# Projections woven between pairs of heads, and softmax denominators inverted by exp(-ln(d)) with a Newton step, in a two-layer cross-attention kernel

## The diff under test

The query projection of layer 1, the output projection and the query projection of layer 0 are cut into halves of three matmuls and placed between pairs of heads. `centre_x` moves from behind layer 1's first maxima to behind `turn_max`. ScalarE computes exp(-ln(d)) of the denominators, and VectorE makes one Newton step and the product with it, in place of VectorE's reciprocal and product. Tables are loaded by `preload_act_table_set`, with Ln and Exp in one set. The order of VectorE's and ScalarE's work in a step is altered.

```diff
-            def q0(t, m):
...
+            def q0_half(t, m, k):
+                if m == 0 and k == 0:
+                    pe.wait_ge(wl_ready, W_ORDER["wq0"])
+                    wait(pe, x_split, t.count(2, 2))
+                if k == 0:
+                    wait(pe, c0_copied, t.count(KC, m + 1 - KC))
+                last = product_half(psA[:, m, :], wq0_hi[:, k, m * P:(m + 1) * P], wq0_lo[:, k, m * P:(m + 1) * P],
+                                    x_hi[:, k, :], x_lo[:, k, :], k == 0, k == KC - 1)
...
             def attention(l, t, tn, tx, ty, tv, to):
-                for p in range(PPC + 1):
-                    scores_pair(l, t, p)
+                if l == 0:
+                    scores_pair(0, t, 0)
+                    scores_pair(0, t, 1)
+                    if ty is not None:
+                        q1_half(ty, 0, 0, tx)
+                    scores_pair(0, t, 2)
+                    scores_pair(0, t, 3)
+                    if ty is not None:
+                        q1_half(ty, 0, 1, tx)
+                    scores_pair(0, t, 4)
+                else:
+                    scores_pair(1, t, 0)
+                    if tx is not None:
+                        out_proj_half(tx, 0, 0)
+                    scores_pair(1, t, 1)
+                    if tx is not None:
+                        out_proj_half(tx, 0, 1)
+                    scores_pair(1, t, 2)
+                    if tx is not None:
+                        out_proj_half(tx, 1, 0)
+                    scores_pair(1, t, 3)
+                    if tx is not None:
+                        out_proj_half(tx, 1, 1)
+                    scores_pair(1, t, 4)
...
                 values(l, t, 0)
-                for p in range(PPC + 1, PAIRS):
-                    scores_pair(l, t, p)
-
+                scores_pair(l, t, 5)
+                if l == 1 and tn is not None:
+                    q0_half(tn, 0, 0)
+                scores_pair(l, t, 6)
                 if l == 0 and ty is not None:
-                    q1(ty, 0, tx)
+                    q1_half(ty, 1, 0, tx)
                 if l == 1 and tn is not None:
-                    q0(tn, 0)
+                    q0_half(tn, 0, 1)
+                scores_pair(l, t, 7)
+                if l == 0 and ty is not None:
+                    q1_half(ty, 1, 1, tx)
+                if l == 1 and tn is not None:
+                    q0_half(tn, 1, 0)
...
                 values(l, t, 1)
...
# TensorE's step
-                    if i == 0:
-                        if first:
-                            folds(0)
-                        centre_x(tx, ty)
+                    if i == 0 and first:
+                        folds(0)
                 if ty is not None:
                     turn_max(1, ty, tx, ty)
+                centre_x(tx, ty)
                 if tv is not None:
                     w1(tv, FG - 2, tx, ty)
                     w1(tv, FG - 1, tx, ty)
-                out_proj(tx)
...
# ScalarE
+            def reciprocals(l, t, c, tx):
+                src = psP if c == 0 else psF
+                wait(act, pv_ready[l], t.count(PAIRS, PPC * (c + 1)))
...
+                act.activation(rden[:], src[:, 1, :], ACT.Ln).then_inc(ln_ready[l], 1)
+                act.wait_ge(ln_ready[l], t.count(KC, c + 1))
+                act.activation(rinv[:], rden[:], ACT.Exp, scale=-1.0).then_inc(rinv_ready[l], 1)
...
                 for p in range(PAIRS):
-                    if tx is not None:
-                        exponential(0, tx, p, tx)
-                    if p == PPC - 1 and ty is not None:
-                        normal_hi(0, ty)
-                    if p == PPC - 1 and tv is not None:
+                    exponential(0, tx, p, tx)
+                    if p == PPC:
+                        reciprocals(0, tx, 0, tx)
+                    if p == PAIRS - 2 and tv is not None:
                         normal_hi(1, tv)
+                if ty is not None:
+                    queries(1, ty)
+                reciprocals(0, tx, 1, tx)
...
-                    if p == PPC - 1 and tx is not None:
-                        for m in range(KC):
-                            copy_sum(m)
...
+                    if p == PPC - 1:
+                        copy_sum(0)
+                    if p == PPC:
+                        copy_sum(1)
+                        if ty is not None:
+                            reciprocals(1, ty, 0, tx)
+                act.wait_ge(c0_copied, tx.count(KC, KC))
...
                 if tn is not None:
-                    queries(0, tn)
+                    queries(0, tn, (0,))
+                if ty is not None:
+                    reciprocals(1, ty, 1, tx)
+                if tn is not None:
+                    queries(0, tn, range(1, KC))
...
# VectorE
-            def normalise(l, t):
-
-                for c in range(KC):
+            def normalise(l, t, cs=range(KC)):
+
+                for c in cs:
                     src = psP if c == 0 else psF
-                    wait(dve, pv_ready[l], t.count(PAIRS, PPC * (c + 1)))
-                    if c > 0:
-                        dve.wait_ge(att_ready[l], t.count(KC, c))
-                    dve.reciprocal(rden[:], src[:, 1, :]).then_inc(rden_ready[l], 1)
-                    dve.wait_ge(rden_ready[l], t.count(KC, c + 1))
-                    dve.tensor_tensor(att[:, c, :], src[:, 0, :], rden[:], ALU.mult).then_inc(att_ready[l], 1)
+                    wait(dve, rinv_ready[l], t.count(KC, c + 1))
+                    dve.tensor_tensor(rden[:], src[:, 1, :], rinv[:], ALU.mult).then_inc(refined[l], 1)
+                    dve.wait_ge(refined[l], t.count(2 * KC, 2 * c + 1))
+                    dve.scalar_tensor_tensor(rden[:], rden[:], 2.0, rinv[:], ALU.subtract, ALU.mult).then_inc(refined[l], 1)
+                    dve.wait_ge(refined[l], t.count(2 * KC, 2 * c + 2))
+                    dve.scalar_tensor_tensor(att[:, c, :], src[:, 0, :], -1.0, rden[:], ALU.mult, ALU.mult).then_inc(att_ready[l], 1)
```

More of the change, by code:

```diff
@@ L174, in build @@
         mx = [sb(f"mx{l}", [P, SUB, H]) for l in range(2)]
-        rden = sb("rden", [P, TOK])
+        rden, rinv = sb("rden", [P, TOK]), sb("rinv", [P, TOK])
         att = sb("att", [P, KC, TOK])
@@ L267, in build @@
         pv_ready = [sem(f"pv{l}_ready") for l in range(2)]
-        rden_ready = [sem(f"rden{l}_ready") for l in range(2)]
+        ln_ready = [sem(f"ln{l}_ready") for l in range(2)]
+        rinv_ready = [sem(f"rinv{l}_ready") for l in range(2)]
+        refined = [sem(f"refined{l}") for l in range(2)]
         att_ready = [sem(f"att{l}_ready") for l in range(2)]
@@ L272, in build @@
         c0_copied = sem("c0_copied")
-        warmed = {m: sem("warmed_" + m) for m in ("exp0", "exp1", "gelu", "sqrt")}
         z1_ready = sem("z1_ready")
@@ L460, in split3, with product_half @@
                 return last
+            def product_half(out, w_hi, w_lo, a_hi, a_lo, start, stop):
+                pe.matmul(out, w_hi, a_hi, start=start, stop=False)
+                pe.matmul(out, w_hi, a_lo, start=False, stop=False)
+                return pe.matmul(out, w_lo, a_hi, start=False, stop=stop)
             def chunks(t, m=None):
@@ L517, in folds, with q0, q1_half @@
                 last.then_inc(kv_ready, 1)
-            def q0(t, m):
-                if m == 0:
+            def q0_half(t, m, k):
+                if m == 0 and k == 0:
                     pe.wait_ge(wl_ready, W_ORDER["wq0"])
                     wait(pe, x_split, t.count(2, 2))
[L524 to L529, removed]
+                if k == 0:
+                    wait(pe, c0_copied, t.count(KC, m + 1 - KC))
+                last = product_half(psA[:, m, :], wq0_hi[:, k, m * P:(m + 1) * P], wq0_lo[:, k, m * P:(m + 1) * P],
+                                    x_hi[:, k, :], x_lo[:, k, :], k == 0, k == KC - 1)
+                if k == KC - 1:
+                    last.then_inc(q_ready[0], 1)
+            def q0(t, m):
+                for k in range(KC):
+                    q0_half(t, m, k)
+            def q1_half(t, m, k, tx):
+                if m == 0 and k == 0:
                     pe.wait_ge(wl_ready, W_ORDER["wq1"])
@@ L533, in q1 @@
                         wait(pe, q_lo_ready[0], tx.count(KC, KC))
-                split3(psA[:, m, :], chunks(wq1_hi, m), chunks(wq1_lo, m), chunks(n_hi[0]), chunks(n_lo[0]),
-                       True, True).then_inc(q_ready[1], 1)
+                last = product_half(psA[:, m, :], wq1_hi[:, k, m * P:(m + 1) * P], wq1_lo[:, k, m * P:(m + 1) * P],
+                                    n_hi[0][:, k, :], n_lo[0][:, k, :], k == 0, k == KC - 1)
+                if k == KC - 1:
+                    last.then_inc(q_ready[1], 1)
+            def q1(t, m, tx):
+                for k in range(KC):
+                    q1_half(t, m, k, tx)
             def centre_x(t, ty):
@@ L611, in values, with out_proj_half @@
                               start=True, stop=True).then_inc(pv_ready[l], 1)
```

(132 more changed lines are left out.)

6 lines of the change are left out of this document (removed).

## The computation

```python
# layer 0 (x: 4 x 1024 x 256, c: 4 x 64 x 256)
q, k, v = heads(x @ Wq.T + bq), heads(c @ Wk.T + bk), heads(c @ Wv.T + bv)
a = softmax(where(mask, -inf, q @ k.T / 4)) @ v
x = layernorm(x + merge(a) @ Wo.T + bo) * gamma + beta
# layer 1, its own weights, causal mask, no output projection
q, k, v = heads(x @ Wq.T + bq), heads(c @ Wk.T + bk), heads(c @ Wv.T + bv)
h = layernorm(merge(softmax(causal(q @ k.T / 4)) @ v) + x) * ln_g + ln_b
out = gelu(h @ W1.T + b1) @ W2.T + b2 + h          # 256 -> 1024 -> 256
```

## Baseline

| what | before |
|---|---|
| the profiled execution's own time / its span | 574.81 us / 572.7 us |
| TensorE busy | 515.0 us (90%) |
| VectorE / ScalarE / GpSimd busy | 386.7 / 297.3 / 191.5 us |
| mean granted TensorE clock | 0.964 |
| share of the chain that ended last: PE / DVE / ACT | 75% / 10% / 7% |
| one Ln-, copy- or exponential-sized activation, 128x512 | 595 to 690 ns |
| n_hi cast, 128x1024 | 1046 ns, 2 a step |
| reciprocals for the denominators, L1093 | 107.4 us in 32 |
| ACT_TABLE_LOAD | 39.8 us in 31 |

### Profiler output for the unedited kernel

One profiled execution on the slowest core, in us unless ns is written; L12 is line 12 of the kernel. 1 busy time (PEld: TensorE's weight loads), 2 busy tenths in 40 slices (PEclk: granted clock), 3 DMA queues, 4 the chain that ended last, 5 costly groups with the idle time before them and its releaser, 6 DMA issues.

```text
span 572.7 us, 6913 instructions
## 1 busy us (share of the span) xinstructions
PE 515.0 (90%) x2288; PEld 332.6 (58%) x2288; DVE 386.7 (68%) x363; ACT 297.3 (52%) x446; POOL 191.5 (33%) x161
## 2 busy tenths in 40 slices
PE   1998978867999999999999999999999997869997
PEld 1654733533584648574757576656656583525776
DVE  2527577479955997399829982999389946777320
ACT  1235244153776266727582668357753775426571
POOL 5221300240064405810470327401733061103753
PEclk9998689797999999999999999999999999989999
DMA  9770061423030605050405140332223130050010
GB/s 267 221 187 0 2 163 35 92 50 99 22 92 13 170 20 125 3 151 37 111 2 138 62 105 21 87 98 64 49 55 88 45 88 1 12 138 1 0 38 37
DMA packets 38527, 42.75 MB, mean 75 GB/s; under 512 B 17763, under 2 KB 21349, under 8 KB 38502
## 3 DMA queue, kind: packets, MB, share of 16 engines
q1 hardware_dynamic: 36244, 41.89, 28.6%
q10 hardware_dynamic: 2258, 0.54, 0.4%
HBM read 11.74 MB, written 5.24 MB: 30 GB/s over the span
## 4 chain that ended last, share of the span: by engine, by line
PE 75%; DVE 10%; ACT 7%; SPq 3%; DMA 2%; issue 2%; ACTq 0%; POOL 0%; DVEq 0%
PE psP L457 8%; PE psP L459 8%; PE psP L458 8%; PE psS L591 6%; PE psA L457 6%; ACT probs L895 5%; PE psA L458 5%; PE psA L459 5%; PE psS L562 4%; PE psP L607 3%; PE psF L653 3%; DVE rden L1093 3%; PE psF L607 3%; PE psP L610 3%; PE psF L610 3%; PE psS L564 2%
## 5 line engine op out<-in xcount | busy, mean ns | idle before, releaser
L1287 POOL TENSOR_TENSOR h_lo<-h_f,h_hi 128x512 fp32r<-128x512 f32 x64 | 83.1, 1301 | 178.2 <-ACT h_hi L877 177.0
L1093 DVE RECIPROCAL rden<-psP 128x512 f32<-128x512 f32 x16 | 53.7, 3355 | 78.6 <-PE psP L610 78.6
L895 ACT ACTIVATE probs<-psS 128x512 f32<-128x512 f32 x128 | 71.5, 595 | 47.7 <-PE psS L597 13.4
L1083 DVE TENSOR_REDUCE mx<-psS 128x8 f32<-128x512 f32 x128 | 82.1, 682 | 16.2 <-PE psS L562 9.0
L591 PE MATMUL psS<-qs,ks 128*128 128x512 f32 x128 | 61.6, 494 | 17.8 <-ACT probs L895 9.9
L875 ACT ACTIVATE h_f<-psP,b1f 128x512 f32<-128x512 f32 x64 | 44.0, 688 | 33.1 <-PE psP L459 30.1
L562 PE MATMUL psS<-kb_hi,q_hi 128*128 128x512 f32 x128 | 56.7, 473 | 4.5 <-DVE mx L1083 3.3
L1093 DVE RECIPROCAL rden<-psF 128x512 f32<-128x512 f32 x16 | 53.7, 3358 | 9.8 <-PE psF L610 9.8
L591 PEld LDWEIGHTS psS<-qs,ks 128*128 128x128 f32 x128 | 24.8, 194 | 60.0 <-ACT probs L895 36.8
L457 PE MATMUL psP<-n_hi,w_hi 128*128 128x512 f32 x128 | 51.2, 400 | 1.7 <-DVE n_lo L1113 1.1
L459 PE MATMUL psP<-n_hi,w_lo 128*128 128x512 f32 x128 | 50.2, 392 | 0.0
(11 more groups left out here) (145 smaller groups left out, 1012.7 us busy)
## 6 DMA issues: line engine op xcount, KB each, us to landing
qs<-q_hi SPq DMA_DIRECT2D x128, 128.0 KB, 2.3
qs<-q_lo SPq DMA_DIRECT2D x64, 128.0 KB, 2.3
x_raw<-in_xT SPq DMA_DIRECT2D x8, 512.0 KB, 4.1
outT<-res SPq DMA_DIRECT2D x16, 256.0 KB, 2.1
raw_w<-in_w1T SPq DMA_DIRECT2D x1, 1024.0 KB, 9.8
raw_w<-in_w2T SPq DMA_DIRECT2D x1, 1024.0 KB, 10.9
ks<-kt_hi_scratch SPq DMA_DIRECT2D x32, 32.0 KB, 1.9
raw_wk<-in_wkT SPq DMA_DIRECT2D x2, 256.0 KB, 4.7
```

Source lines behind the costliest of these rows:

```text
L895: act.activation(probs[:, p % NPB, :], psS[:, p % 2, :], ACT.Exp, scale=SCALE).then_inc(pr_ready[l], 1)
L1083: dve.tensor_reduce(mx[l][:, i, c * HC:(c + 1) * HC], psS[:, c, :].rearrange("p (h k) -> p h k", k=KEYS), AXX, ALU.max).then_inc(mx_ready[ ...
L1093: dve.reciprocal(rden[:], src[:, 1, :]).then_inc(rden_ready[l], 1)
L1287: pool.tensor_tensor(h_lo[:, g, :], h_f[:, g % NHF, :], f(h_hi[:, g, :]), ALU.subtract).then_inc(h_lo_ready, 1)
```

## A guess before measuring

TensorE, busy 58.28 of 60.00 us a full step, was taken as the bound, so only gaps could be won. Gains of 0.3 and 0.6 us in 8 steps (7 us) plus 1.5 us: 574.5 - 8.5 = 566 us, range 556 to 573.

## Timing with the edit

The edit cost 5.4% of the run time.

The changed kernel takes 605.22 us (median of 4 runs, 604.6 to 606.91) against 574.43 us for the kernel before in the same rounds; the ratio is 1.0542, 95% interval 1.0513 to 1.0572. The forecast was 566 us with a range of 556 to 573, faster than before; the measured time lies above all of it.

What follows compares the result with a forecast made beforehand.

Steps and rivals of the forecast that it cites:

- the cost of Ln and Exp in the pairs of heads: Pairs of heads, both layers: woven pairs with Ln and Exp in them gain 0.9 us in each of 8 steps.
- the stages outside the pairs: Full step outside the pairs of heads: no term of their own; the 0.9 us counts the pairs' stretches only.
- the first steps and the drain: Start and end of the kernel: 1.5 us gained, as the chain through VectorE is less hidden there.
- Where the bottleneck sits: Full step: TensorE busy 58.28 of 60.00 us, no matmul removed, so only gaps between matmuls can be won.
- ScalarE's chain, counted too short: Layer 1, second half: copy, Ln, Exp ahead of exponential 5; values wait for exponential 7; 8.2 us to next stage, today 8.4.
- From the output projection to w2 in layer 1: Layer 1 in a full step, woven halves with Ln and Exp: gain 0.3 us.
- From the first pair to w1 in layer 0: Layer 0: woven halves fill real waits; 11.9 us where the trace has 12.5, gain 0.6 us.
- Layer 1's first half can't gain from the weave: Layer 1: pair 2 needs the first exponential, after the table load, 2.85 us in; values near 5.6 us, today 5.7.
- VectorE's saved time was idle time: VectorE: the 3.36 us reciprocal leaves, but the time saved falls mostly where VectorE idles.
- The way to slower that I named: Both layers: Ln, Exp delay exponentials 5 to 7 about 1.3 us, woven halves stall; 0.6 us/step lost, 579 us; slower 0.13.

## Looking back

### Why the prediction was wrong

The main cause of the 30.8 us is that the inversion of the denominators went to ScalarE, with Ln and Exp between the exponentials that TensorE waits for. With Ln, Exp, the Newton step and their table loads alone added to the kernel before, it took 602.9 us where 574.2 was measured beside it: 28.7 us. In a full step of that run TensorE's waits for exponentials rose from 1.4 to 3.4 us, and the step from 60.09 to 62.45 us; the rest of the 28.7 us lies in the first steps and behind the full ones, where other costs of that part act too. The rest of the change, weave and moved orders, adds only 2.4 us net to that, but not because each is small: with the weave undone and all else as changed the kernel took 632.6 us, and with the weave and what it needs alone 588.3.

The step of my prediction that failed is the cost of Ln and Exp in the pairs of heads. I forecast that woven pairs with Ln and Exp in them gain 0.9 us a step. With the weave and without Ln and Exp they gained 0.8; in the changed kernel they lost 1.7 (1.15 in layer 0, 0.56 in layer 1), and 1.6 of this came back when only the reciprocal went back to VectorE. Two further terms failed: the stages outside the pairs, which I held constant, lost 1.25 us a step, and the first steps and the drain, for which I added a gain of 1.5 us, lost 17.9.

- **Where the bottleneck sits.** I reasoned that TensorE, busy 58.28 of 60.00 us, bounds the step and that only gaps could change. That held for the kernel before, and it is the reason why a delay elsewhere shows at once: the full step grew by 2.96 us with not one matmul more. Ln and Exp of 0.6 us each stand ahead of exponential 5, whose bank a later pair wants, and each layer's stretch from first to second values grew by 1.0 us (5.31 to 6.29 and 5.01 to 6.07).
- **ScalarE's chain, counted too short.** From layer 1's first values to w2 I counted 8.2 us with a copy, Ln and Exp in it, and the changed kernel took 8.73 (8.36 before). From exponential 4 to the second values it took 4.1 us (377.42 to 381.51), and 2.66 us stand behind these, so a count of 8.2 leaves 1.4 us between the first values' beginning and exponential 4. The kernel before had 2.0 us there (325.23 to 327.23), and so had the changed one (375.41 to 377.42, 345.55 to 347.55). From the output projection to w2 in layer 1 I forecast a gain of 0.3 us and it lost 0.6. From the first pair to w1 in layer 0 I counted 11.9 us against 12.5; the kernel before had 12.1 to 12.3 in its full steps, and the changed one 13.35. With the weave alone it was 11.87 us: the count fits a kernel without Ln and Exp.
- **The wait that I did not look for.** The second output sum was moved behind a reciprocal and a product on VectorE (3.34 and 1.23 us), and layer 0's first values wait for the bank that it frees: 1.22 us in a full step. The diff showed it, and my sum has no term for it. Moving that sum forward gave 0.6 us of 605, within the runs' spread, because the first half projection then waited 0.94 us for its n_lo behind it: the weave wants n_lo early too. Only with the sum right behind n_lo and ahead of the reciprocal, in the kernel with the weave alone, were both waits gone (3.96 us from first pair to first values instead of 5.21).
- **The stage that I held constant.** w2 to the turned maxima took 1.1 us more. The square of the centred sum now follows exponential 7, so GpSimd's sum began 13.1 us after layer 1's first pair instead of 5.1, its later work slid, and both statistics waited for GpSimd (0.59 and 0.17 us in one step). With the square, the first step's weights and the output sum put back the kernel took 594.1 us and a full step 61.72 instead of 63.05 us; w2 to the turned maxima was 0.62 us of that. The square is not all of it: with the weave alone, the square at its old place, that stage was as long as in the changed kernel, 18.34 us.
- **The first steps and the drain.** I added a gain of 1.5 us for them. They lost 12.9 and 5.0 us, more than the full steps together. Of the 12.9 us, 12.0 lie between the first and the second of layer 0's turned maxima, where ScalarE and VectorE are the path. A table load of 1.28 us at 38.56 us, which the kernel before doesn't have, made TensorE wait 2.23 us for layer 0's negated maxima instead of 0.91. The output projection of the first step began at 63.24 us instead of 56.17, because ScalarE did Ln and Exp, then 4.8 us of weights, and only then the cast of the attention result; and in the second step VectorE's reciprocal and product of the deviation now lie between two maxima, for which TensorE waited 4.38 us (part of it came back later in that step). Not all of the 12.0 us is due to Ln and Exp: this stretch was 7.6 us longer than before with the weave alone and 8.0 with Ln and Exp alone, and both have the table load. ScalarE, VectorE, GpSimd and TensorE there:

```profile
38.56 1.28 ACT L1021 ACT_TABLE_LOAD   x1
...
53.41 0.63 ACT L962 ACTIVATE rinv<-rden 128x512 f32<-128x512 f32 x1
...
56.82 1.88 ACT L904 CAST w_hi<-raw_w 128x2048 fp32r<-128x2048 f32 x1
58.61 1.04 ACT L1041 CAST q_hi<-att 128x1024 fp32r<-128x1024 f32 x1
...
59.68 3.41 DVE L1271 TENSOR_TENSOR q_lo<-att,q_hi 128x1024 fp32r<-128x1024 f32 x1 [3.47 <-ACT q_hi L1041]
...
59.67 2.34 POOL L1294 TENSOR_TENSOR x_lo<-x_raw,x_hi 128x1024 fp32r<-128x1024 f32 x1
...
63.24 0.77 PE L464 MATMUL psA<-q_hi,wo_hi 128*128 128x512 f32 x1 [4.88 <-DVE q_lo L1271]
...
86.94 0.80 PE L581 MATMUL psS<-kb_hi,q_hi 128*128 128x512 f32 x1 [4.38 <-DVE mx L1154]
```

- **What held.** Layer 1's first half can't gain from the weave, because the table load that the output projection used to hide now stands behind it: pair 2 came 3.5 us after the first pair (forecast: 2.85 us and one exponential). VectorE's saved time was idle time: its idle time before L1162, the first instruction behind the denominators, is 135.9 us in the whole. The way to slower that I named, Ln and Exp holding up exponentials 5 to 7, was the mechanism; I gave it 0.13 and priced it at 0.6 us a step, 579 us, where that part alone cost 2.36 us a step and the run with it took 602.9 us.
- **Why undoing it gives less than adding it costs.** With the reciprocal back on VectorE in the changed kernel it took 595.1 us, 10 us less, and a full step stayed at 62.9: the pairs became 1.63 us shorter, but the weave brings TensorE to layer 1's maxima while VectorE still works on the 3.35 us reciprocal, and the stages of the maxima became 1.54 us longer. The parts overlap, so their single costs (28.7 and 14.1 us) don't add to 30.8.

The Trainium skill, page "ScalarE: Activation LUTs", section "Table sets: the hidden batching unit", states that one set holds both exp and ln. The trace agrees: Exp starts at 348.67, 0.62 us after Ln, with no ACT_TABLE_LOAD between them. What the pair costs in a full step is its place among the exponentials: table loads are four a step as before. The one load more on TensorE's path is that of the first step.

How the loss before the fourth step splits between the table load, the later work of ScalarE and VectorE, and TensorE's clock stays open, and so does what makes up the 5.0 us behind the full steps. The granted clock from 40 to 80 us was 0.74 in the changed kernel and 0.83 before. From 60 to 64 us of the changed kernel, in which TensorE was busy for 0.76 us, it was 0.50, and the matmuls behind start 0.43 us apart (the 1.2 GHz level), where in the full steps they start 0.23 us apart.

### What to carry to other kernels

When work is moved from an idle engine's long instruction to another engine's short ones, ask what stands in that engine's queue behind them: 1.2 us between exponentials, in front of a double-buffered bank, cost 1.0 us or more of TensorE each time, while the 3.36 us reciprocal on VectorE had cost TensorE no wait in a full step. When work is woven into waits, list what each piece needs and who else waits on the engine that makes it; a wait that one moved instruction removes comes back at the next instruction in the same queue. Price the first and last steps apart from the full ones, and try each part alone on the kernel before, since taking it out of the changed kernel can hide its price. When a new call loads tables, look for the loads that it adds: here one of 1.28 us stood on the path of the first step in every variant.

### What the runs showed of the hardware

VectorE's subtraction for the attention rest took 1.20 us in a full step and 3.41 us in the first, where it began at 59.68 us, 0.01 us behind a GpSimd subtraction of 2.34 us; in the kernel before the same happened to the weights' rest, 3.57 us for two that take 0.86 us when nothing runs beside them, and the attention rest took 1.22 us. The Trainium skill, page "SBUF — State Buffer", section "Who interferes with whom", states that a VectorE instruction with two SBUF inputs contends with a GpSimd instruction that reads SBUF. The 2.2 us added to the first subtraction agree, about the length of GpSimd's. So what moves in time can also move into such an overlap, and 2.2 us of the first step's 7.1 us delay of the output projection are of this kind.
